# The token stage of a convolution, attention and expert kernel: where key, value and permutation products stand, how gates are formed and loaded

### What is the reference?

```python
def attn(x):                       # x: (images, tokens, 64), normed t
    Q, K, V = x @ Wq.T + bq, x @ Wk.T + bk, x @ Wv.T + bv
    scores = einsum('bti,btj->btij', Q, K) / sqrt(64)   # 64 x 64 per token
    return einsum('btij,btj->bti', softmax(scores, -1), V)

def ffn(x):                        # 8 experts, the best two of each token
    probs = softmax(xf @ gate_w + gate_b)
    top2_vals, top2_idx = top_k(probs, 2)
    cw = zeros((N, 8)).at[arange(N)[:, None], top2_idx].add(top2_vals)
    return sum(cw[:, e, None] * (gelu(xf @ W1[e] + b1[e]) @ W2[e] + b2[e]) for e in range(8))

t = t + attn(layernorm(t))
t = t + ffn(layernorm(t))
```

### What does the change do?

- The key and query product of the next group is split in two, one part between the halves of unit 0's scores and one behind them; the value product goes between the halves of unit 1, the permutation between those of unit 3 (it stood behind the scores of unit 2). ScalarE's copies of keys and values are split likewise. Each unit's scores wait for that unit's `qd` alone. VectorE's closing of a group (`attend`) and the norms of the expert stage's first tiles move to other units.
- `y` is stored with the key slot innermost, so the product writes with a stride of 8 elements and the reduction reads its elements side by side.
- Gates: the exponential is formed from a tanh, exp(x) = (1 + tanh(x/2)) / (1 - tanh(x/2)), with more small operations on VectorE.
- The second layer's bias of the experts leaves `moe_ps` (a product over 512 columns, with gate rows loaded again by a DMA) and is added in `out_ps` (256 columns), with `g_rows` as it stands in SBUF.
- The last tile's gates come in one DMA of one row of 128 per expert, where there were four of two experts with all four places.

```diff
-        y_sb = sb("y", [TP, 2, 8, C])
+        y_sb = sb("y", [TP, 2, C, 8])
...
-        g_rows = sb("g_rows", [4 * E, TP])
-        gt_f = sb("gt_f", [E, 2, BT])
+        g_rows = sb("g_rows", [4 * E, 2, TP])
         gates = sb("gates", [EH, E // 2, 2, 2, 2 * TP])
+        last_gates = sb("last_gates", [EH, E, TP])
...
                     sp.wait_ge(s_wc, c + 1)
-                    sp.dma_start(g_dram[c].rearrange("(r t) -> r t", t=TP), g_rows[:]).then_inc(s_gst, 16)
+                    sp.dma_start(g_dram[c].rearrange("(r t) -> r t", t=TP), g_rows[:, c % 2]).then_inc(s_gst, 16)
                     sp.wait_ge(s_gst, 16 * (c + 1))
-                    spread_gates(c, 0)
-                    wait(sp, s_moe, E * (c - 1))
-                    sp.dma_start(gt_f[:, c % 2], g_dram[c].rearrange("(e t) -> e t", t=BT)).then_inc(s_gf[c % 2], 16)
-                    spread_gates(c, 1)
-                    spread_gates(c, 2)
+                if c == NTB - 1:
+                    src = g_dram[c:c + 1].rearrange("o (e s t) -> o e s t", e=E, t=TP)[:, :, 0, :]
+                    sp.dma_start(last_gates[:], src.to_broadcast([EH, E, TP])).then_inc(s_lg, 16)
+                elif c < NTB:
+                    for i in range(3):
+                        spread_gates(c, i)
                 if c >= 2:
...
-            def project(q):
+            def keys(q, part):
 
                 if q == 0:
                     pe.wait_ge(s_late, LATE_CONSTS)
                     pe.wait_ge(s_ones, 1)
                     pe.wait_ge(s_u1, NTB)
                     pe.wait_ge(s_nt, 1)
-                wait(pe, s_kqc, q)
-                for k in range(units(q)):
+                if part == 0:
+                    wait(pe, s_kqc, q)
+                for k in range(2 * part, min(2 * part + 2, units(q))):
                     first = (q * GU + k) * 4
                     i = mm(kq_ps[:, k, :], nt[:, first:first + 4].rearrange("c r a t -> c (r a t)"), w_qkv[:, 0:2 * C])
-                i.then_inc(s_kq, 1)
+                    if k == units(q) - 1:
+                        i.then_inc(s_kq, 1)
+
+            def values(q):
+
                 wait(pe, s_at, 3 * (q - 2))
                 wait(pe, s_vs, q)
                 n, first = units(q) * 4, q * GU * 4
                 mm(mix_ps[:, 0:n * 16], w_v[:].rearrange("c h j -> c (h j)"), nt[:, first:first + n, 0, :]).then_inc(s_vt, 1)
 
-            def scores(n):
+            def scores(n, half):
 
                 q, k = divmod(n, GU)
-                if k == 0:
+                if k == 0 and half == 0:
                     pe.wait_ge(s_ks, q + 1)
-                if n == 0:
+                if n == 0 and half == 0:
                     pe.wait_ge(s_tsf, NTB)
                     pe.wait_ge(s_thf, NTB)
-                    pe.wait_ge(s_qf, 1)
-                elif k == 0 or n == 1:
-                    pe.wait_ge(s_qd, q + 1)
-                for r in range(4):
-                    if n == 0 and r == 2:
-                        pe.wait_ge(s_g1, 2 * NTB)
-                        pe.wait_ge(s_nt, NTB)
-                    if r % 2 == 0:
-                        wait(pe, s_ex, 2 * (n - 1) + r // 2 + 1)
+                elif n == 0:
+                    pe.wait_ge(s_g1, 2 * NTB)
+                    pe.wait_ge(s_nt, NTB)
+                if half == 0:
+                    pe.wait_ge(s_qd, n + 1)
+                wait(pe, s_ex, 2 * (n - 1) + half + 1)
+                for r in (2 * half, 2 * half + 1):
                     rows = slice(32 * r, 32 * (r + 1))
...
-                    pe.wait_ge(s_gf[c % 2], 16 * (c // 2 + 1))
-                    mm(moe_ps[0:C, 0:n], w_2b[:], gt_f[:, c % 2, 0:n], True, False)
                 cols = slice(e % 2 * C, e % 2 * C + C)
                 src = he[:, e, 0:halves(c), 0:pairs(c) * TP]
-                i = mm(moe_ps[cols, 0:n], w_2[:, e, :], src, e == 1, e >= E - 2)
+                i = mm(moe_ps[cols, 0:n], w_2[:, e, :], src, e < 2, e >= E - 2)
...
-                pe.wait_ge(s_mo, c + 1)
                 wait(pe, s_o, c)
                 if c == 0:
                     pe.wait_ge(s_y, NU)
+                pe.wait_ge(s_wc, c + 1)
+                mm(out_ps[:, 0:columns(c) * C], g_rows[:, c % 2], w_2b[:, 0:columns(c) * C], True, False)
+                pe.wait_ge(s_mo, c + 1)
                 for l in range(columns(c)):
-                    i = mm(out_ps[:, l * C:(l + 1) * C], mo[:, place(l):place(l) + TP], two_ident[:])
+                    i = mm(out_ps[:, l * C:(l + 1) * C], mo[:, place(l):place(l) + TP], two_ident[:], False, l == columns(c) - 1)
...
-                scores(n)
+                scores(n, 0)
                 if k == 0 and q + 1 < NG:
-                    project(q + 1)
+                    keys(q + 1, 0)
+                if k == 1 and q + 1 < NG:
+                    values(q + 1)
+                if k == 3 and q >= 1:
+                    permute(q - 1)
+                scores(n, 1)
+                if k == 0 and q + 1 < NG and units(q + 1) > 2:
+                    keys(q + 1, 1)
                 if n:
                     sums(n - 1)
-                if k == 2 and q >= 1:
-                    permute(q - 1)
                 if n == T_UNIT:
...
-            def gate_exp(c):
+            def gate_tanh(c):
                 act.wait_ge(s_gl, c + 1)
                 act.wait_ge(s_g, GATES * c + 2)
                 wait(act, s_w, GWS * (c - 1))
-                A(ge[:, c % 2, 0:columns(c)], gl[:, c % 2, 0:columns(c)], ACT.Exp).then_inc(s_ge, 1)
+                A(ge[:, c % 2, 0:columns(c)], gl[:, c % 2, 0:columns(c)], ACT.Tanh, scale=0.5).then_inc(s_ge, 1)
 
             def gate_copies(c):
                 act.wait_ge(s_wt, c + 1)
-                wait(act, s_gst, 16 * c)
-                A(g_rows[:], misc[0:4 * E, 0:TP], ACT.Copy).then_inc(s_wc, 1)
+                wait(act, s_gst, 16 * (c - 1))
+                wait(act, s_ot, c - 1)
+                A(g_rows[:, c % 2], misc[0:4 * E, 0:TP], ACT.Copy).then_inc(s_wc, 1)
...
+                    copy_values(0)
             for n in range(NU):
                 q, k = divmod(n, GU)
                 exps(n, 0)
                 exps(n, 1)
                 if k == 0 and q + 1 < NG:
-                    prepare(q + 1)
+                    copy_keys(q + 1)
+                if k == 1 and q + 1 < NG:
+                    copy_values(q + 1)
                 if n == T_UNIT:
                     c_copy(0)
                 if n == L_UNIT + 1:
-                    gate_exp(0)
+                    gate_tanh(0)
...
+                    if e == 2 and c + 1 < NTB:
+                        gate_tanh(c + 1)
                     if e == 2 and c >= 1:
                         moe_copy(c - 1)
-                    if e == 2 and c + 1 < NTB:
-                        gate_exp(c + 1)
                     if e == W_AT and c + 1 < NTB:
...
             def first_diagonals():
 
                 dve.wait_ge(s_pr, PRS)
                 for k in range(GU):
-                    i = V.tensor_tensor(qd[:, 0, k], zq[:, k].unsqueeze(1).to_broadcast([TP, 8, C]),
-                                        slot[:, 0].unsqueeze(2).to_broadcast([TP, 8, C]), ALU.mult)
-                    if k == 0:
-                        i.then_inc(s_qf, 1)
-                i.then_inc(s_qd, 1)
+                    V.tensor_tensor(qd[:, 0, k], zq[:, k].unsqueeze(1).to_broadcast([TP, 8, C]),
+                                    slot[:, 0].unsqueeze(2).to_broadcast([TP, 8, C]), ALU.mult).then_inc(s_qd, 1)
 
             def collect(n):
 
                 q, k = divmod(n, GU)
                 dve.wait_ge(s_r, n + 1)
-                V.tensor_tensor(y_sb[:, n % 2], a_ps[:, n % 2, :].rearrange("p (t i) -> p t i", i=C), over_c(slot[:, 1]), ALU.mult).then_inc(s_y, 1)
+                V.tensor_tensor(y_sb[:, n % 2].rearrange("p i t -> p t i"), a_ps[:, n % 2, :].rearrange("p (t i) -> p t i", i=C), over_c(slot[:, 1]), ALU.mult).then_inc(s_y, 1)
                 dve.wait_ge(s_y, n + 1)
                 if k == 0:
                     wait(dve, s_pm, q - 1)
-                V.tensor_reduce(nd[:, q % 2, k, :], y_sb[:, n % 2].rearrange("p t i -> p i t"), AX.X, ALU.add).then_inc(s_nd, 1)
+                V.tensor_reduce(nd[:, q % 2, k, :], y_sb[:, n % 2], AX.X, ALU.add).then_inc(s_nd, 1)
...
             def gate_second(c):
 
                 s, n, p = c * GWS, columns(c), c % 2
+                tanh, power = ge[:, p, 0:n], g_p[:, 0:n]
                 dve.wait_ge(s_ge, c + 1)
-                V.tensor_reduce(g_sum[:, 0, 0:n], ge[:, p, 0:n], AX.X, ALU.add).then_inc(s_w, 1)
+                V.tensor_scalar(g_den[:, 0:n], tanh, 1.0, -1.0, ALU.subtract, ALU.mult).then_inc(s_w, 1)
                 dve.wait_ge(s_w, s + 1)
+                V.reciprocal(g_den[:, 0:n], g_den[:, 0:n]).then_inc(s_w, 1)
+                dve.wait_ge(s_w, s + 2)
+                V.scalar_tensor_tensor(power, tanh, 1.0, g_den[:, 0:n], ALU.add, ALU.mult).then_inc(s_w, 1)
+                dve.wait_ge(s_w, s + 3)
```

(118 more changed lines are left out.)

### What did one profiled run look like?

One profiled execution on the slowest core, in us unless ns is written; L12 is line 12 of the kernel. 1 busy time (PEld: TensorE's weight loads), 2 busy tenths in 40 slices (PEclk: granted clock), 3 DMA queues, 4 the chain that ended last, 5 costly groups with the idle time before them and its releaser, 6 DMA issues. The chain is left out here.

```text
span 1264.8 us, 25935 instructions; the slowest of 8 cores (1253.1 to 1264.8 us)
## 1 busy us (share of the span) xinstructions
PE 1178.5 (93%) x9169; PEld 980.6 (78%) x9169; DVE 1137.5 (90%) x4090; ACT 1032.6 (82%) x1090; POOL 736.7 (58%) x867
## 2 busy tenths in 40 slices
PE   5999999999999999999999999999988999988998
PEld 3888889998999899998999998999976533323444
DVE  7699999999999999999999999899978578778783
ACT  3998999898999889998999899899934577756574
POOL 2899988876767767876788555456544123231000
PEclk9998999999999999999999999999978699989796
DMA  1998899999999999999999799799910000000454
GB/s 37 241 252 224 224 258 244 222 244 220 245 238 244 232 225 235 236 240 228 229 244 236 181 232 255 200 252 258 238 38 1 1 1 1 1 1 5 158 189 149
DMA packets 67994, 226.30 MB, mean 179 GB/s; under 512 B 24193, under 2 KB 26331, under 8 KB 67859
## 3 DMA queue, kind: packets, MB, share of 16 engines
q1 hardware_dynamic: 67864, 224.64, 70.8%
HBM read 221.09 MB, written 3.53 MB: 178 GB/s over the span
## 5 line engine op out<-in xcount | busy, mean ns | idle before, releaser
L539 PE MATMUL t_ps<-tab,hx 112*124 112x116 f32 (+1 forms) x7200 | 830.5, 276 | 36.8 <-DVE acc L895 26.4
L539 PEld LDWEIGHTS t_ps<-tab,hx 112*124 112x124 f32 (+1 forms) x7200 | 809.6, 191 | 65.7 <-DVE acc L895 42.8
L895 DVE CUSTOM_DVE_ANT_0 t_ps<-t_ps,hy 124x261 f32<-124x261 f32 (+1 forms) x1600 | 630.2, 460 | 13.3 <-PE t_ps L539 12.5
L662 ACT ACTIVATE ab<-ab,hat_bias 112x1488 f32<-112x1488 f32 (+1 forms) x336 | 452.3, 1402 | 0.4 <-DMA ab<-px_dram 0.4
L938 POOL TENSOR_TENSOR dy<-iota_y,py 128x522 f32<-128x522 f32 x224 | 221.4, 989 | 229.4 <-DVE hx L847 228.9
L847 DVE TENSOR_SCALAR hx<-ab 112x1488 f32<-112x1488 f32 (+1 forms) x224 | 217.9, 973 | 11.7 <-POOL hy L962 5.2
L895 DVE DVE_READ_ACCUMULATOR2_ANT acc<- 124x1 f32 (+1 forms) x1600 | 219.6, 137 | 0.0
L962 POOL TENSOR_TENSOR hy<-dy,mask 128x522 f32<-128x522 f32 x224 | 213.1, 973 | 2.0 <-DVE hx L847 2.0
L652 ACT ACTIVATE dy<-dy 128x1044 f32<-128x1044 f32 (+1 forms) x112 | 109.2, 975 | 50.0 <-POOL dy L938 49.8
L670 ACT ACTIVATE hx<-ab 112x1488 f32<-112x1488 f32 (+1 forms) x112 | 146.5, 1308 | 0.0
L1500 ACT ACTIVATE e<-s_ps 128x1024 f32<-128x1024 f32 x98 | 95.0, 1021 | 39.6 <-PE s_ps L1255 39.6
(11 more groups left out here) (163 smaller groups left out, 863.0 us busy)
## 6 DMA issues: line engine op xcount, KB each, us to landing
ab<-px_dram SPq DMA_DIRECT2D x192, 651.0 KB, 7.3
ab<-px_dram SPq DMA_DIRECT2D x144, 504.0 KB, 7.0
gates<-g_dram SPq DMA_DIRECT2D x28, 512.0 KB, 6.4
px_dram<-px_raw SPq DMA_DIRECT2D x4, 279.0 KB
x_in<-in_x_dram SPq DMA_DIRECT2D x6, 128.0 KB, 8.7
s_in<-samp_dram SPq DMA_DIRECT2D x6, 128.0 KB, 10.2
out_dram<-o_sb SPq DMA_DIRECT2D x6, 128.0 KB, 6.3
px_dram<-px_raw SPq DMA_DIRECT2D x3, 216.0 KB
```

The costliest lines, as they stand in the source:

```text
L539: return nc.tensor.matmul(t_ps[0:m, slot(n, p), 0:YC], hx[:, g % 2, first:first + m], tab[:, g * YC:(g + 1) * YC], start=True, stop=True)
L662: nc.scalar.activation(v, v, ACT.Abs, bias=hat_bias[:, 0:1]).then_inc(s_ab, 1)
L895: i = V.tensor_tensor_reduce(out=tv, in0=tv, in1=hy[0:m, g % 2, l], scale=1.0, scalar=0.0, op0=ALU.mult, op1=ALU.add, accum_out=acc[0:m, g ...
```

### How long did it take before?

| | |
|---|---|
| time, median of 3 runs | 1265.06 us (1263.99 to 1266.38) |
| the profiled execution's own time | 1266.57 us |
| its span on the slowest core (core 2) | 1264.8 us |
| spans of the 8 cores | 1253.1 to 1264.8 us |
| busy over the span | TensorE 93%, VectorE 90%, ScalarE 82%, GpSimd 58% |

### What did the forecast say?

No engine was taken as full in the attention, TensorE as the limit in the expert stage. 1265 - 14 - 3 - 3 = 1245 us, set at 1247 for waits partly coming back on ScalarE, range 1236 to 1259.

### Faster or slower?

Change in run time: +4.5%.

The changed kernel takes 1318.83 us (1317.82 to 1333.94), the kernel before 1265.17 us in the same comparison: 1.045 times as long, 95% interval 1.042 to 1.048.

A forecast was written before the change was run, and what follows sets the result against it.

The forecast's parts named there:

- Now they fill the time in which TensorE waits for the exponentials of the half before: Attention: key and value products, no longer behind both score halves, fill TensorE's waits; part of 1.2 us per group.
- The forecast gain of 14 us in the attention: Attention: 1.2 us per group, half of the at most 2.3 us taken as winnable, over 12 groups.
- VectorE's reduction counts nothing: Attention: key-slot order should make the 1.07 us reduction cheaper, but VectorE isn't the limit, so no gain counted.
- The feared way to slower: Attention: strided product 0.69 to 1.07 us, reduction no faster, VectorE sets a 13.3 us period: 1269 us; slower 0.06.
- The expert stage, forecast at 6 us: Expert stage, TensorE-limited at 11 us per tile: 3 us from the halved bias product, 3 us from gates.
- The other 3 us: End of expert stage: table loads gone, last gates 2 to 3 us earlier, small last load shortens gate waits.
- up to 6 us for that: Expert stage: up to 6 us more if the clock, 0.55 in the last 25 us, doesn't fall; outside the sum.

### Why was the prediction wrong?

The forecast was 1247 us, faster; measured were 1318.83 us, slower by 53.7 us.

**The main cause.** The change brought two costs into the attention, a late closing step of VectorE (`attend`) and products that stand between the halves of the scores, and about 21 us of gains. With `attend` put back at unit 3 and the key, value and permutation products put back behind both halves of the scores, the kernel takes 1243.48 us: the two together cost 75.4 us (1318.83 - 1243.48), while the rest of the change is worth 21.4 (1264.87 - 1243.48; 1264.87 us is the kernel before, measured beside these kernels). With `attend` put back alone it takes 1271.90 us, with the halves together alone 1279.04 us. The late `attend` is the larger of two, not the only one.

**The step that failed first: "Now they fill the time in which TensorE waits for the exponentials of the half before".** The prediction took TensorE's work for a group of four units as fixed at 10.6 us, with 1.07 us for a unit's scores, and the places between the halves as free. Two things were wrong with it. The places were mostly not waits: the value product went into unit 1 and the permutation into unit 3, where both halves of the scores had taken 1.14 us together, with no wait between them; only unit 0, at 1.69 us, had one. In three of four units that is 3.2 us more per group. With this order alone put into the kernel before, that kernel went from 1264.9 to 1272.7 us, and from the third group to the eleventh each became nothing but TensorE's pieces, 14.1 us. In the seven groups that had taken 12.96 us each this costs 7.8 us, and 4.9 us in the first two. The last three, which had taken 15.9, 16.2 and 14.1 us, give 5.7 us back, because the value product, which stands later in this order, no longer waits for `attend`. In the changed kernel, which with both costs away does a group in 11.95 us, the same order costs 28.4 us. The page "TensorEngine Tiling (Array Packing)" of the Trainium skill (Key Properties) says that a change of the tiling mode drains the engine. That fits what the runs show here, where a product over more rows starts only when the half before it ends; no run tells a drain from rows that are simply in use.

**The step that was left out, with the larger cost: what the moved value product waits for.** The prediction put this wait at nothing. The diff shows it, on the third step of an `attend`; the prediction did not follow it to VectorE's loop. The change moves `attend` behind the collection of the last unit of the group, which itself needs the sums that TensorE has just finished. From the end of those sums it takes 3.4 us (product 1.09, reduction 0.69, reciprocal 0.88, twice 0.30, and gaps), and TensorE has one half of scores, 1.06 us, to do meanwhile. So it stands for 2.38 us, 23.8 us in ten recorded instances. As the value product stands ahead of unit 1's second half, the sums of the unit before and the next scores, ScalarE then waits 4.36 us. Before the change the same product waited 0.15 us in five recorded instances and 1.09 to 1.75 us in three, 5.3 us in all.

**The clock.** The prediction asked whether the clock would recover at the end, and not whether new holes would lower it in the attention. Behind the hole the granted clock is at 1.2 GHz for about 7 us, and the pieces there cost 3.0 us more than the same ones in the kernel without the hole (0.99, 2.01, 1.86, 2.02 and 1.10 us, where there 0.63, 1.06, 1.00, 1.25 and 1.00). That group is one of the longer ones, 19.7 us from `zq` to `zq`; others behind a hole take 18.0 us and more. With `attend` back the clock is 1.00 from 1040 to 1160 us. The 46.9 us that `attend` costs are 23.8 us of recorded holes and about 23 us besides. That the clock is this second part is argued. Over the attention the granted clock averages 0.84 in 240.7 us, and 0.94 in 192.6 us with `attend` back; what is missing from full speed is 38.5 us against 11.6 us. By this estimate the clock takes 27 us more, which is enough for all of it. No run had the hole without the fall.

**What was right, and what came right by luck.** The forecast gain of 14 us in the attention is there once both costs are away: twelve groups go from 161.9 to 143.4 us, 18.5 us less. But it isn't the gain that was forecast, 1.2 us in each of twelve groups, in good part by filled waits. In the kernel without the two costs the products stand behind both halves again. The seven groups that had taken 12.96 us gain 6.3 us in all, 0.9 each, and 12.8 us come from the last three, 46.27 us before and 33.43 now. The prediction took 12.96 us for every group and did not look at these three, in which the value product waited 1.75, 1.09 and 1.74 us for `attend`, with half clock behind the first two. The number is near by luck. Which part of the change does it (each unit's own wait for `qd`, the later value product or the moved norms) was not separated. VectorE becomes the limit (38.76 of 40 us busy). That VectorE's reduction counts nothing was right, by another way: the product with a strided write went from 0.69 to 1.08 us as the reduction went from 1.07 to 0.69. The feared way to slower, a strided write without a faster reduction, did not come.

**The expert stage, forecast at 6 us, gave 3.4 us** on the slowest core; the median of the stage over the eight cores went from 81.3 to 77.2 us, 4.1 us. TensorE's bias product fell from 1.07 to 0.69 us, six times, 2.3 us where 3 were forecast, and the table loads of ScalarE from 1160 us on fell from 13 to 1, so tanh runs with Gelu's table. The other 3 us were to come from earlier last gates and shorter waits for gates, and those waits grew: they were 10.6 us before, over all seven tiles; they are 10.8 us for the first six, and 4.26 us more for the small last load, which takes 5.9 us to land. The chain of waits now runs through another loop: gate weights, their store to DRAM (1.40 us, once 3.90), their spreading (4.4 to 6.8 us), the first gating that needs it, and the ranks queued behind that gating on VectorE, which the next gate weights need. The page "ScalarE: Activation LUTs" of the Trainium skill (Table sets) advises to batch activations by table set; the loads that went away agree. The clock at the end was 1.00 where it was 0.55. The prediction allowed up to 6 us for that, and the whole stage gained less.

### What carries over to other kernels?

And when work moves in an engine's program order, follow every wait of the moved instruction to the place of its releaser in the other engine's order: two moves that look harmless alone, the value product into a unit and `attend` behind one more collection, made a chain of 3.4 us with 1.06 us of work to cover it. A short hole on TensorE cost about twice its length here, 46.9 us for 23.8 us of recorded holes, as the clock fell behind it; so short holes that recur are worth more than they look. And a rate read from one group of a loop holds for that group: three of the twelve here were 1.2 to 3.3 us longer, and they held 12.8 of the 18.5 us that the attention could gain.

### What did the runs show of the hardware?

On VectorE the stride costs where it is, on the write as on the read: a product of 128x512 elements writing every eighth takes 1.08 us where it took 0.69; a reduction reading every 64th takes 1.07 us and one that reads side by side 0.69. The page "SBUF — State Buffer" of the Trainium skill (section "Door 1: The DMA port swizzle") speaks of 16-byte lines, each crossing of which costs; both strides here (32 and 256 bytes) are wider than such a line and cost nearly the same, 0.39 and 0.38 us, which agrees.

Half clock followed holes shorter than those of the change. In the kernel before, the value product waited 1.75 us at 1117 us and 1.09 us at 1133 us; the granted clock was 0.50 from 1117.2 to 1121.0 us and from 1133.5 to 1139.0 us. In the 3.1 us ahead of the first TensorE had been busy for 1.41 us, and in the 2.4 us ahead of the second for 1.32 us.

The two costs do not add up: taken away alone they give back 46.9 and 39.8 us, together 75.4 us and not 86.7. That a part of the work of the halves apart runs while TensorE would stand anyway is the likely reason; it is argued, not shown.
